# The decoder kernel's last stage: third norm and the gated product's copy ahead of the other copies on ScalarE, the up product's copy two quarters later

## The chip, the cores and the metric

The kernel runs on one core of a Trainium2 chip. The metric is the device time of one execution in microseconds, as the median of several runs. Each profile shows one execution; its span runs from the first to the last instruction.

## The reference

A decoder layer on x of 8 batches x 128 tokens x 512, in three parts, each added to x behind a norm without weights:

```python
x = x + attn(layernorm(x), Wq, Wk, Wv, Wo)
x = x + xattn(layernorm(x), ctx, ctx, Wq, bq, Wk, bk, Wv, bv, proj_k, proj_v, Wm, bm)
x = x + ffn(layernorm(x), A_w, B_w, Wq_w, keys)
```

`attn` has 32 heads over 8 groups of keys and values; each head is half a sliding-window attention and half a gated linear attention. `xattn` has 16 heads of 8 channels, where the 512 columns of one batch attend to 32 projected columns of the context. `ffn` is what this change is about:

```python
q = einsum('bsd,rd->bsr', x, Wq_w)
scores = einsum('bsr,er->bse', q, keys)              # 64 experts
gate = softmax over the 16 largest scores, 0 elsewhere
z = einsum('bsd,nd->bsn', x, A_w)                     # 512 = 64 experts x rank 8
out = einsum('bsn,on->bso', z * gate, B_w) * 2.0
```

## The kernel before, in words

Each engine has its own program, written out by hand, and they meet only in semaphores. An engine executes its instructions in the order written, so an instruction that waits holds back all behind it on that engine. There are eight PSUM banks of 128 x 512 floats.

The first part of the program computes the attention in 64 steps (8 groups of heads by 8 batches). Then comes the last stage, with the loop `for s in range(2, B)`, which stands once in each engine's program (L886 TensorE, L1288 ScalarE, L1713 VectorE, L1907 GpSimd). In it four batches are in work at once: `s` in the cross attention, `fa = s - 2` in the third norm, the router and the begin of the down product, `fb = s - 3` in the end of the down product, its gating and the up product, and `fc = s - 4` in the output. An iteration has four quarters, one for each tile t of 128 columns of the cross attention. Each quarter has the same ring of work for its tile, which sets the beat of the loop:

- TensorE computes the scores (L686, `xscores`) and transposes the probabilities of an earlier tile (L759, `xtranspose`).
- VectorE takes the maximum and subtracts it (L1524, L1529), and sums the exponentials of the tile before (L1604, L1608).
- ScalarE takes the exponential (L1090, `xexp`) and copies the transposed probabilities from the bank `Sp` to `pxT` (L1203, `copy_xt`). The next transposes need that bank empty.
- GpSimd multiplies with the reciprocals (L1876, `xnorm`).

In between lies the rest. At the end of an iteration VectorE adds the cross attention to x (L1612), takes the moments and puts the variance in `ve3` (L1617 to L1625), then computes the gate of `fb` (L1644 to L1649). ScalarE's third norm (`normalise3`, L1180 to L1196) is a chain of eight activations, seven with one element per partition and the last, `h`, with 512. TensorE transposes `h` (L791, `tokens`), ScalarE copies the result (L1224, L1225), and the router's scores (L797) and the down product (L802, L806, L808 with `h3T`) follow. ScalarE's `copy_z` (L1250) copies the finished down product with the gate's reciprocal to `zs`, GpSimd's `gated` (L1884) multiplies it with the gate to `zg`, TensorE transposes that (L835, `turn`), ScalarE copies it (L1243) and VectorE takes its low part (L1655), and the up product follows (L802, L806, L808 with `zgT`). ScalarE's `copy_f` (L1256) copies the up product, times 2, to `fs`, GpSimd's `finish` (L1892) adds x to it into `fin`, and SyncE's queue stores `fin` to memory. The next up product (`begin_up`) waits for `fs`, since it uses the same bank.

The waits that the change touches:

```python
pe.wait_ge(xn_ok, t + 1)      # xtranspose: GpSimd's ex
pe.wait_ge(xt_ok, t)          # xtranspose: the pxT copy of the tile before
act.wait_ge(ve3_ok, b + 1)    # normalise3
act.wait_ge(z_ps, b + 1)      # copy_z: the down product
act.wait_ge(gate_steps, 3 * b + 3)   # copy_z: the gate's reciprocal
pool.wait_ge(fs_ok, b + 1)    # finish
```

In the second quarter TensorE's order is `xscores(s, 1)`, `xtranspose(NT * s - 1)`, `tokens(fa)`, `turn(fb)`, so the transposes at L759 come ahead of those of `h` and `zg`.

Of the kernel before, what the change touches and what calls it, by code (L numbers as in the profile page):

```python
# [39 lines left out]
NT = HID // P  # L40
# [95 lines left out]
def program(nc, ctx, x, consts, small, ctxT, proj, keysT, Wr, Wq, Wk, Wv, Wo, AT, BT, out):  # L136
# [300 lines left out]
    def spread(ap, n):  # L437
        return ap.unsqueeze(2).broadcast_to([ap.shape[0], ap.shape[1], n])
# [501 lines left out]
    def _(act):  # L940
# [141 lines left out]
        def copy_query(b):  # L1082
            act.wait_ge(qx_ps, b + 1)
            if b >= 2:
                act.wait_ge(xs_ps, NT * (b - 1))
            act.activation(qx[:, b % 2, :], b_query[:, :], ACT.Identity, bias=bq).then_inc(qx_ok, 1)

        def xexp(t):
            act.wait_ge(xsub_ok, t + 1)
            act.activation(ex[:, t % 3, :, :], ex[:, t % 3, :, :], ACT.Exp).then_inc(xexp_ok, 1)  # L1090
# [87 lines left out]
        def normalise3(b):  # L1178
            act.wait_ge(ve3_ok, b + 1)
            act.activation(ln3[:, :], ve3[:, :], ACT.Ln).then_inc(norm3, 1)  # L1180
            act.wait_ge(norm3, 7 * b + 1)
            act.activation(y3[:, :], ln3[:, :], ACT.Exp, scale=-0.5).then_inc(norm3, 1)
            act.wait_ge(norm3, 7 * b + 2)
            act.activation(nta3[:, :], y3[:, :], ACT.Copy, scale=ve3[:, 0:1]).then_inc(norm3, 1)
            act.wait_ge(norm3, 7 * b + 3)
            act.activation(ntb3[:, :], nta3[:, :], ACT.Copy, scale=y3[:, 0:1]).then_inc(norm3, 1)
            act.wait_ge(norm3, 7 * b + 4)
            act.activation(ntc3[:, :], ntb3[:, :], ACT.Identity, scale=-0.5, bias=c15[:, 0:1]).then_inc(norm3, 1)
            act.wait_ge(norm3, 7 * b + 5)
            act.activation(rs3[:, :], y3[:, :], ACT.Copy, scale=ntc3[:, 0:1]).then_inc(norm3, 1)  # L1190
            act.wait_ge(norm3, 7 * b + 6)
            act.activation(shift3[:, :], nm3[:, :], ACT.Copy, scale=rs3[:, 0:1]).then_inc(norm3, 1)
            act.wait_ge(norm3, 7 * b + 7)
            if b:
                act.wait_ge(h3T_ps, b)
            act.activation(h3[:, :], xs[:, b, :], ACT.Identity, scale=rs3[:, 0:1], bias=shift3[:, 0:1]).then_inc(h3_ok, 1)  # L1196

        def copy_xt(b, i):
            t = NT * b + i
            act.wait_ge(xt_ps, t + 1)  # L1200
            if b >= 2:
                act.wait_ge(xv_ps, b - 1)
            act.activation(pxT[:, b % 2, :, i * P:(i + 1) * P], b_turned[:, :].rearrange("p (j n) -> p j n", j=XJ),  # L1203
                           ACT.Copy).then_inc(xt_ok, 1)

        def copy_vT(b):
            act.wait_ge(vbT_ps, b + 1)
            if b >= 2:
                act.wait_ge(xv_ps, b - 1)
            act.activation(vbT[:, b % 2, :], b_query[:, 0:P], ACT.Copy).then_inc(vbT_ok, 1)  # L1210

        def copy_mix(b):
            act.wait_ge(xv_ps, b + 1)
            if b:
                act.wait_ge(wm_ps, b)
            act.activation(xo[:, :], b_mix[:, :], ACT.Copy).then_inc(xo_ok, 1)

        def copy_h3T(b):
            act.wait_ge(h3T_ps, b + 1)
            if 0 < b < END:  # L1220
                act.wait_ge(z_ps, b)
                act.wait_ge(h3T_lo_ok, b)
            turned = b_route[:, :].rearrange("p (c t) -> p c t", c=C)
            act.activation(h3T_hi_of[b][:, :, :], turned, ACT.Copy)  # L1224
            act.activation(h3T_of[b][:, :, :], turned, ACT.Copy).then_inc(h3T_ok, 1)  # L1225

        def copy_router_scores(b):
            act.wait_ge(rs_ps, b + 1)
            if b:
                act.wait_ge(marks, 4 * b - 2)  # L1230
            act.activation(sc[:, :], b_route[:, 0:E_NUM], ACT.Copy).then_inc(sc_ok, 1)

        def exp_router(b):
            act.wait_ge(nt_ok, b + 1)
            if b:
                act.wait_ge(gate_steps, 3 * b - 2)
            act.activation(esc[:, :], sc[:, :], ACT.Exp, bias=ntop[:, 0:1]).then_inc(es_ok, 1)

        def copy_zT(b):
            act.wait_ge(zT_ps, b + 1)  # L1240
            if 0 < b < END:
                act.wait_ge(f_ps, b)
            act.activation(zgT_hi_of[b][:, :, :], z_of[b][:, :].rearrange("p (c t) -> p c t", c=C), ACT.Copy).then_inc(zT_ok, 1)  # L1243

        def copy_z(b):
            act.wait_ge(z_ps, b + 1)
            if b:
                act.wait_ge(zg_ok, b)
            act.wait_ge(gate_steps, 3 * b + 3)
            act.activation(zs[:, :], b_z[:, :], ACT.Copy, scale=grz[:, 0:1]).then_inc(zs_ok, 1)  # L1250

        def copy_f(b):
            act.wait_ge(f_ps, b + 1)
            if b:
                act.wait_ge(fin_ok, b)
            act.activation(fs[:, :], f_of[b][:, :], ACT.Copy, scale=SCALING).then_inc(fs_ok, 1)  # L1256
# [30 lines left out]

        for s in range(2, B):  # L1288
            fa, fb, fc = s - 2, s - 3, s - 4
            copy_xt(s - 1, 2)  # L1290
            if fc >= 0:
                copy_f(fc)
            normalise3(fa)
            xexp(NT * s)
            if fb >= 0:
                copy_z(fb)
            if s < END:
                copy_query(s + 1)

            copy_xt(s - 1, 3)  # L1300
            copy_h3T(fa)
            if fb >= 0:
                copy_zT(fb)
            xexp(NT * s + 1)
            copy_vT(s)

            copy_mix(s - 1)
            copy_xt(s, 0)
            copy_router_scores(fa)
            xexp(NT * s + 2)  # L1310

            copy_xt(s, 1)
            exp_router(fa)
            xexp(NT * s + 3)
# [437 lines left out]
    def _(pool):  # L1752
# [59 lines left out]
        def own_keys(b):  # L1812
            if b >= 2:
                pool.wait_ge(xs_ps, NT * (b - 1))
            pool.tensor_tensor(kbd[:, b % 2, :, :], kvx[:, 0, b, :].unsqueeze(1).broadcast_to([P, XH, XK]),
                               spread(hms[:, :], XK), ALU.mult).then_inc(kbd_ok, 1)
# [44 lines left out]
        def split_up(c):  # L1861
            u = NUMBER["q", KVH + 1, c]
            pool.wait_ge(hi_ok, u + 1)
            pool.tensor_tensor(wq_lo[1][:, c, :], raw[:, u % SLOTS, :], wq_hi[1][:, c, :].bitcast(F32),  # L1864
                               ALU.subtract).then_inc(bt_ok, 1)
# [8 lines left out]
        def xnorm(t):  # L1874
            pool.wait_ge(xrz_ok, t + 1)
            pool.tensor_tensor(ex[:, t % 3, :, :], ex[:, t % 3, :, :], spread(xrz[:, t % 2, :], XK),  # L1876
                               ALU.mult).then_inc(xn_ok, 1)

        def gated(b):
            pool.wait_ge(zs_ok, b + 1)  # L1880
            pool.wait_ge(gate_steps, 3 * b + 1)
            if b:
                pool.wait_ge(zT_ps, b)
            pool.tensor_tensor(zg[:, :].rearrange("p (e r) -> p e r", r=RANK),  # L1884
                               zs[:, :].rearrange("p (e r) -> p e r", r=RANK),
                               spread(gt[:, :], RANK), ALU.mult).then_inc(zg_ok, 1)

        def finish(b):
            pool.wait_ge(fs_ok, b + 1)
            if b >= 2:  # L1890
                pool.wait_ge(stored[b % 2], 16 * (b // 2))
            pool.tensor_tensor(fin[:, b % 2, :], fs[:, :], xs[:, b, :], ALU.add).then_inc(fin_ok, 1)  # L1892
# [14 lines left out]
        for s in range(2, B):  # L1907
            fa, fb, fc = s - 2, s - 3, s - 4
            xnorm(NT * s - 1)
            if fb >= 0:  # L1910
                gated(fb)
            if s == 2:
                split_up(0)

            xnorm(NT * s)
            if fc >= 0:
                finish(fc)
            lo_h3T(fa)
            if s == 2:
                split_up(1)  # L1920

            xnorm(NT * s + 1)
            if s + 1 < B:
                own_keys(s + 1)
            if s == 2:
                split_up(2)

            xnorm(NT * s + 2)
            if s + 1 < B:
                own_values(s + 1)  # L1930
            if s == 2:
                split_up(3)
# [42 lines left out]
```

## Time and profile before

| | |
|---|---|
| median of 3 runs | 889.28 us (889.0 to 891.36) |
| the profiled execution, its own time | 884.26 us |
| its span | 882.5 us |
| TensorE busy | 834.2 us, 95% |
| VectorE busy | 653.7 us, 74% |
| GpSimd busy | 558.1 us, 63% |
| ScalarE busy | 525.0 us, 59% |
| bytes read, written | 28.59 MB, 2.10 MB |

A busy matmul engine is not one at its peak, since matmuls are pipelined and their ends are modelled. Neighbouring rows of ScalarE overlap: an instruction's start comes before the end of the one ahead, so a chain is measured from start to start. The loop of the last stage runs from about 747 to 850 us of the span: the iterations s = 4 to 7 are each 17.5 us long.

### The profile page before, as it was taken

To read this page: it belongs to the slowest core of one execution; us is meant where nothing else is said; L and a number is where in the kernel's file an instruction comes from. 1 tells how busy PE (TensorE), PEld (TensorE's weight loads), DVE (VectorE), ACT (ScalarE), POOL (GpSimd) and SP (SyncE) were. 2 spreads that over 40 slices of the span, in tenths; PEclk is the share of its full clock that TensorE was granted. 3 is DMA by queue.
4 is the path that set the end of the run, shared out by engine and by line. 5 is a ranking of instruction groups with operands and counts; after the bars stand their busy time and mean duration, and the time that the engine had idled before them with its cause. 6 is when DMAs were issued, how large, how long until landed. Compare 5 with 4: busy or idle time off the path is not lost. (4 is left out here: it accounts for less than half of the span.)

```text
span 882.5 us, 15397 instructions
## 1 busy us (share of the span) xinstructions
PE 834.2 (95%) x4956; PEld 684.5 (78%) x4956; DVE 653.7 (74%) x1276; ACT 525.0 (59%) x1386; POOL 558.1 (63%) x557
## 2 busy tenths in 40 slices
PE   4699999999999999999999999999999997899887
PEld 3688888888888888888888888888887864456555
DVE  7646878677777877787778686868787889877743
ACT  2655566566665656565656475756565545765763
POOL 0456766767676767685767685858586734755451
PEclk9999999999999999999999999999999999999999
DMA  7511011111100110011011101010101000000000
GB/s 246 150 35 48 13 50 37 31 29 38 37 25 25 36 38 25 25 36 37 25 27 47 37 13 48 25 37 13 49 1 49 1 1 1 1 13 13 13 25 36
DMA packets 26783, 31.68 MB, mean 36 GB/s; under 512 B 2624, under 2 KB 15168, under 8 KB 26704
## 3 DMA queue, kind: packets, MB, share of 16 engines
q1 hardware_dynamic: 26704, 30.70, 11.6%
q8 instruction: 41, 0.67, 0.3%
q14 instruction: 38, 0.31, 0.1%
HBM read 28.59 MB, written 2.10 MB: 35 GB/s over the span
## 5 line engine op out<-in xcount | busy, mean ns | idle before, releaser
L1764 POOL TENSOR_TENSOR qr<-qs,cst 128x512 f32<-128x512 f32 x64 | 83.1, 1299 | 148.5 <-ACT qs L1040 148.5
L1040 ACT ACTIVATE qs<-bank 128x512 f32<-128x512 f32 x64 | 38.3, 598 | 120.7 <-PE bank L570 120.7
L568 PE MATMUL bank<-wq_hi,hT_hi 128*128 128x512 f32 x256 | 109.5, 428 | 0.0
L1048 ACT ACTIVATE eq<-qs,qmx 128x128 f32<-128x128 f32 x256 | 99.7, 399 | 14.1 <-DVE qmx L1418 14.1
L635 PE MATMUL bank<-wo_hi,oF 128*128 128x512 f32 x256 | 104.6, 408 | 0.0
L570 PE MATMUL bank<-wq_hi,hT_lo 128*128 128x512 f32 x256 | 101.1, 395 | 0.0
L636 PE MATMUL bank<-wo_lo,oF 128*128 128x512 f32 x256 | 100.7, 393 | 0.0
L569 PE MATMUL bank<-wq_lo,hT_hi 128*128 128x512 f32 x256 | 100.1, 391 | 0.0
L1418 DVE TENSOR_REDUCE qmx<-qs 128x4 f32<-128x512 f32 x64 | 43.8, 685 | 74.9 <-ACT qs L1040 74.9
L529 PE MATMUL bank<-wkv_hi,hT_hi 128*128 128x256 f32 x256 | 87.2, 341 | 8.2 <-ACT v L989 3.5
L1757 POOL TENSOR_TENSOR qswap<-qs,cst 128x256 f32<-128x256 f32 x128 | 91.7, 739 | 0.0
L1770 POOL TENSOR_TENSOR qr<-qr,qswap 128x512 f32<-128x512 f32 x64 | 81.6, 1274 | 9.2
L1778 POOL TENSOR_TENSOR pw<-pw,srz 128x384 f32<-128x384 f32 x64 | 53.2, 832 | 49.4 <-DVE srz L1454 49.4
L1066 ACT ACTIVATE ob<-bank 128x512 bf16<-128x512 f32 x64 | 38.2, 597 | 68.4 <-PE bank L625 68.4
L531 PE MATMUL bank<-wkv_hi,hT_lo 128*128 128x256 f32 x256 | 73.3, 286 | 0.0
L610 PEld LDWEIGHTS bank<-qdT,dec 128*128 128x128 f32 x512 | 65.2, 191 | 10.4 <-issue 10.0
L530 PE MATMUL bank<-wkv_lo,hT_hi 128*128 128x256 f32 x256 | 73.2, 286 | 0.0
L1876 POOL TENSOR_TENSOR ex<-ex,xrz 128x512 f32<-128x512 f32 x32 | 34.4, 1075 | 58.2 <-DVE xrz L1608 58.1
L598 PEld LDWEIGHTS bank<-krT,qrT 128*128 128x128 f32 x512 | 65.6, 191 | 3.4 <-ACT qrT L1055 0.6
L625 PE MATMUL bank<-pT,v 128*128 128x512 f32 x128 | 67.4, 609 | 0.3 <-DVE pT L1468 0.3
L610 PE MATMUL bank<-qdT,dec 128*128 128x128 f32 x512 | 67.5, 275 | 0.0
L1774 POOL TENSOR_TENSOR eq<-eq,qrz 128x512 f32<-128x512 f32 x64 | 66.8, 1043 | 0.0
(212 smaller groups left out, 2330.9 us busy)
## 6 DMA issues: line engine op xcount, KB each, us to landing
raw<-in_Wq SPq DMA_DIRECT2D x32, 256.0 KB, 2.8
raw<-in_Wo SPq DMA_DIRECT2D x32, 256.0 KB, 2.7
xs<-in_x SPq DMA_DIRECT2D x8, 256.0 KB, 4.6
raw<-in_Wk SPq DMA_DIRECT2D x16, 128.0 KB, 2.3
raw<-in_Wv SPq DMA_DIRECT2D x16, 128.0 KB, 2.8
ctx_sb<-in_ctxT SPq DMA_DIRECT2D x4, 512.0 KB, 7.1
out_x<-fin SPq DMA_DIRECT2D x8, 256.0 KB, 2.0
raw<-in_AT SPq DMA_DIRECT2D x4, 256.0 KB, 2.6
```

What stands on the lines that cost most here:

```text
L529: pe.matmul(to, hi[c], wkv_hi[:, c, :], start=(c == 0), stop=False)
L531: mm = pe.matmul(to, lo[c], wkv_hi[:, c, :], start=False, stop=(c == C - 1))
L568: pe.matmul(Qp[:, :], hi[c], wq_hi[k % 2][:, c, :], start=(c == 0), stop=False)
L569: pe.matmul(Qp[:, :], hi[c], wq_lo[k % 2][:, c, :], start=False, stop=False)
L570: mm = pe.matmul(Qp[:, :], lo[c], wq_hi[k % 2][:, c, :], start=False, stop=(c == C - 1))
L610: mm = pe.matmul(Lp[:, i * P:(i + 1) * P], dec[:, b, P + LO[i]:P + LO[i] + P], qdT[:, i, :], start=True, stop=True)
L635: pe.matmul(Wp[:, :], oF[:, g, :], wo_hi[k % 2][:, g, :], start=(g == 0), stop=False)
L636: mm = pe.matmul(Wp[:, :], oF[:, g, :], wo_lo[k % 2][:, g, :], start=False, stop=(g == GRP - 1))
L1048: op = act.activation(eq[:, g, :], qs[:, g, :], ACT.Exp, bias=qmx[:, g:g + 1], accum_out=qsm[:, g:g + 1])
L1757: op = pool.tensor_tensor(to[:, :, half], src[:, :, other], sin, ALU.mult)
L1764: pool.tensor_tensor(qr[:, :, :], qs[:, :, :], table(K_COS, GRP), ALU.mult).then_inc(qrope_a, 1)
L1770: pool.tensor_tensor(qr[:, :, :], qr[:, :, :], qswap[:, :, :], ALU.add).then_inc(qrope_ok, 1)
```

## The change

In ScalarE's loop the third norm and `copy_z` come first, then `copy_xt` and `xexp`; `copy_f` moves from the first quarter to the third, behind `copy_mix`. In GpSimd's loop `finish` moves from the second quarter to the third, behind `own_keys`. The order of TensorE, VectorE and SyncE is the same, and no wait is added or removed. The code in front of the loop and behind it is the same.

```diff
--- before.py
+++ after.py
@@ -1287,13 +1287,11 @@
 
         for s in range(2, B):
             fa, fb, fc = s - 2, s - 3, s - 4
-            copy_xt(s - 1, 2)
-            if fc >= 0:
-                copy_f(fc)
             normalise3(fa)
-            xexp(NT * s)
             if fb >= 0:
                 copy_z(fb)
+            copy_xt(s - 1, 2)
+            xexp(NT * s)
             if s < END:
                 copy_query(s + 1)
 
@@ -1305,6 +1303,8 @@
             copy_vT(s)
 
             copy_mix(s - 1)
+            if fc >= 0:
+                copy_f(fc)
             copy_xt(s, 0)
             copy_router_scores(fa)
             xexp(NT * s + 2)
@@ -1913,8 +1913,6 @@
                 split_up(0)
 
             xnorm(NT * s)
-            if fc >= 0:
-                finish(fc)
             lo_h3T(fa)
             if s == 2:
                 split_up(1)
@@ -1922,6 +1920,8 @@
             xnorm(NT * s + 1)
             if s + 1 < B:
                 own_keys(s + 1)
+            if fc >= 0:
+                finish(fc)
             if s == 2:
                 split_up(2)
 
```

ScalarE at the beginning of an iteration (the iterations s = 4 to 7; at s = 3 without `fs`), before:

```order
L1203 ACTIVATE pxT<-bank 128x4x128
L1256 ACTIVATE fs<-bank 128x512
L1180 ACTIVATE ln_115<-ve_114 128x1
L1182 ACTIVATE y_116<-ln_115 128x1
L1184 ACTIVATE nta_117<-y_116,ve_114 128x1
L1186 ACTIVATE ntb_118<-nta_117,y_116 128x1
L1188 ACTIVATE ntc_121<-ntb_118,c_123 128x1
L1190 ACTIVATE rs_119<-y_116,ntc_121 128x1
L1192 ACTIVATE shift_122<-nm_120,rs_119 128x1
L1196 ACTIVATE h_153<-xs,shift_122,rs_119 128x512
L1090 ACTIVATE ex<-ex 128x512
L1250 ACTIVATE zs<-bank,grz 128x512
```

And with the change, the same place:

```order
L1180 ACTIVATE ln_115<-ve_114 128x1
L1182 ACTIVATE y_116<-ln_115 128x1
L1184 ACTIVATE nta_117<-y_116,ve_114 128x1
L1186 ACTIVATE ntb_118<-nta_117,y_116 128x1
L1188 ACTIVATE ntc_121<-ntb_118,c_123 128x1
L1190 ACTIVATE rs_119<-y_116,ntc_121 128x1
L1192 ACTIVATE shift_122<-nm_120,rs_119 128x1
L1196 ACTIVATE h_153<-xs,shift_122,rs_119 128x512
L1250 ACTIVATE zs<-bank,grz 128x512
L1203 ACTIVATE pxT<-bank 128x4x128
L1090 ACTIVATE ex<-ex 128x512
L1086 ACTIVATE qx<-bank,cs 128x512
```

The norm starts the iteration, `zs` follows it at once, and `pxT` and `ex` stand behind `zs`; `fs` is gone from here and stands between `xo` (L1216) and the `pxT` of the third quarter.

GpSimd from the gated product `zg` to `vbd` of the fourth quarter, before:

```order
L1884 TENSOR_TENSOR zg<-zs,gt 128x512
L1876 TENSOR_TENSOR ex<-ex,xrz 128x512
L1892 TENSOR_TENSOR fin<-fs,xs 128x512
L1871 TENSOR_TENSOR h3T_lo<-h3T,h3T_hi 128x512
L1876 TENSOR_TENSOR ex<-ex,xrz 128x512
L1815 TENSOR_TENSOR kbd<-kvx,hms 128x512
L1876 TENSOR_TENSOR ex<-ex,xrz 128x512
L1809 TENSOR_TENSOR vbd<-kvx,cs 128x128
```

And with the change:

```order
L1884 TENSOR_TENSOR zg<-zs,gt 128x512
L1876 TENSOR_TENSOR ex<-ex,xrz 128x512
L1871 TENSOR_TENSOR h3T_lo<-h3T,h3T_hi 128x512
L1876 TENSOR_TENSOR ex<-ex,xrz 128x512
L1815 TENSOR_TENSOR kbd<-kvx,hms 128x512
L1892 TENSOR_TENSOR fin<-fs,xs 128x512
L1876 TENSOR_TENSOR ex<-ex,xrz 128x512
L1809 TENSOR_TENSOR vbd<-kvx,cs 128x128
```

`fin` has moved past `h3T_lo`, one `ex` and `kbd`, and stands now ahead of the `ex` of the fourth quarter.

## Rows read from the trace of the kernel before

**Rows 1.** The page, part 1: busy time of TensorE, its share and its instructions.

```profile
PE 834.2 (95%) x4956; PEld 684.5 (78%) x4956; DVE 653.7 (74%) x1276; ACT 525.0 (59%) x1386; POOL 558.1 (63%) x557
```

**Rows 2.** Waits of TensorE, 747 to 850 us: in total, times, longest.

```profile
PE bank L759 <- POOL ex L1876: 6.3, 8, 2.2
PE bank L835 <- POOL zg L1884: 5.5, 4, 1.4
```

**Rows 3.** Chain of waits, 785 to 825 us: start, length, what.

```profile
799.47 0.59 ACT fs L1256
...
804.03 1.09 POOL zg L1884
...
805.16 0.66 PE bank L835 x4
```

**Rows 4.** Timeline of ScalarE, batch s = 5: start, length, instruction, [idle time before].

```profile
798.97 0.60 ACT L1203 ACTIVATE pxT<-bank 128x512 f32<-128x512 f32 x1 [2.38 <-PE bank L759]
799.47 0.59 ACT L1256 ACTIVATE fs<-bank 128x512 f32<-128x512 f32 x1
799.94 0.20 ACT L1180 ACTIVATE ln<-ve 128x1 f32<-128x1 f32 x1
...
802.05 0.81 ACT L1196 ACTIVATE h<-xs,shift,rs 128x512 f32<-128x512 f32 x1
802.77 0.62 ACT L1090 ACTIVATE ex<-ex 128x512 f32<-128x512 f32 x1
803.29 0.67 ACT L1250 ACTIVATE zs<-bank,grz 128x512 f32<-128x512 f32 x1
803.86 0.67 ACT L1086 ACTIVATE qx<-bank,cs 128x512 f32<-128x512 f32 x1
...
808.46 0.60 ACT L1203 ACTIVATE pxT<-bank 128x512 f32<-128x512 f32 x1 [0.80 <-PE bank L759]
```

**Rows 5.** Timeline of VectorE, batch s = 5.

```profile
798.55 0.15 DVE L1625 TENSOR_SCALAR ve<-mv 128x1 f32<-128x1 f32 x1
798.66 0.23 DVE L1644 SCALAR_TENSOR_TENSOR gt<-sc,esc 128x64 f32<-128x64 f32 x1
```

**Rows 6.** Timeline of TensorE, batch s = 5.

```profile
799.70 1.08 PE L808 MATMUL bank<-wq_hi,h3T_lo 128*128 128x512 f32 x4
...
802.72 0.66 PE L759 MATMUL bank<-cst,ex 128*128 128x128 f32 x4 [0.21 <-POOL ex L1876]
803.21 0.60 PE L791 MATMUL bank<-cst,h 128*128 128x128 f32 x4
805.16 0.66 PE L835 MATMUL bank<-cst,zg 128*128 128x128 f32 x4 [1.36 <-POOL zg L1884]
```

**Rows 7.** Timeline of GpSimd, batch s = 5.

```profile
801.62 1.05 POOL L1876 TENSOR_TENSOR ex<-ex,xrz 128x512 f32<-128x512 f32 x1 [3.32 <-DVE xrz L1608]
...
806.26 1.28 POOL L1892 TENSOR_TENSOR fin<-fs,xs 128x512 f32<-128x512 f32 x1
...
810.39 1.05 POOL L1876 TENSOR_TENSOR ex<-ex,xrz 128x512 f32<-128x512 f32 x1 [1.63 <-DVE xrz L1608]
811.40 1.05 POOL L1815 TENSOR_TENSOR kbd<-kvx,hms 128x512 f32<-128x512 f32 x1
814.36 1.05 POOL L1876 TENSOR_TENSOR ex<-ex,xrz 128x512 f32<-128x512 f32 x1 [1.91 <-DVE xrz L1608]
```

**Rows 8.** Timeline of VectorE, batches s = 2 and 3.

```profile
749.63 0.15 DVE L1625 TENSOR_SCALAR ve<-mv 128x1 f32<-128x1 f32 x1
...
764.28 1.04 DVE L1644 SCALAR_TENSOR_TENSOR gt<-sc,esc 128x64 f32<-128x64 f32 x1
```

**Rows 9.** Timeline of TensorE, batches s = 2 and 3.

```profile
753.17 0.66 PE L759 MATMUL bank<-cst,ex 128*128 128x128 f32 x4
...
769.15 0.66 PE L759 MATMUL bank<-cst,ex 128*128 128x128 f32 x4 [1.24 <-POOL ex L1876]
```

**Rows 10.** Timeline of GpSimd, end of batch s = 2.

```profile
763.95 1.29 POOL L1864 TENSOR_TENSOR wq_lo<-raw,wq_hi 128x512 fp32r<-128x512 f32 x1
```

## The prediction, made before the changed kernel ran

> **What bounds the kernel now.** I read the page first: TensorE is busy for 834.2 us, 95% of the span [rows 1]. So only time in which TensorE stands idle, or work taken off it, can change the end, and this change takes nothing off it. The waits of TensorE in the stretch of the last stage (747 to 850 us, where all edits lie) say where it stands idle: 5.5 us in 4 waits of up to 1.4 us at L835, the transposes of the gated product, for GpSimd's `zg`, and 6.3 us in 8 waits at L759 for GpSimd's `ex` [rows 2]. The four waits at L835 are one in each of the batches s = 4 to 7. The chain of waits shows what ends them: ScalarE's copy of the up product `fs`, the third norm, `zs`, GpSimd's `zg`, the transposes [rows 3]. The reader is to see there that `fs`, which only the output store needs, stands on the path of `zg`. I take the batch s = 5 as the pattern; the others repeat it at 17.5 us.
>
> **ScalarE, part by part (s = 5).** Now the order is `pxT` 798.97, `fs` 799.47, norm from 799.94 to `h` at 802.05, `ex` 802.77, `zs` 803.29 [rows 4]. From the start of the norm to the start of `h` are 2.11 us, from `h` to the next 0.72, from `zs` to the next 0.57, from `pxT` to the next 0.50. Three instructions leave the place ahead of `zs`: `pxT` (0.50), `fs` (0.47), `ex` (0.52). The norm waits for VectorE's `ve3`, which ends at 798.70 [rows 5]; by 0.04 us for the signal it starts at 798.74. I use 0.04 for each signal: `zg` ends at 805.12 and L835 starts at 805.16 [rows 3]. Then `h` is at 800.85, `zs` at 801.57, its end (0.67 us long) at 802.24. It is 1.72 us earlier. The matmuls that `zs` needs (L808, from 799.70 for 1.08 us, end 800.78 [rows 6]) are done 0.8 us before.
>
> **GpSimd.** `zg` comes behind `ex` of L1876 (start 801.62) on its queue; the next instruction there starts 1.01 us after such an `ex` (810.39 to 811.40) [rows 7]. So `zg` starts at 802.63 instead of 804.03 and, at 1.08 us, ends at 803.71. It gains 1.40 us, less than `zs`, because the queue is now the limit.
>
> **TensorE.** The price lies at L759, the transposes of the last quarter but one. They need the turned bank to be emptied by `pxT`, which now stands behind `zs`: it starts at 801.57 + 0.57 = 802.14, takes 0.60, ends at 802.74, and L759 can start at 802.78. Now it starts at 802.72, held by GpSimd's `ex` [rows 6]. That is 0.06 us lost. L791 follows 0.49 us later (802.72 to 803.21), and L835 0.54 us behind that at the earliest (0.60 long, overlapping by 0.06, as idle time 1.36 before 805.16 shows). So L835 starts at 803.81, held by TensorE's own work rather than by `zg` (803.75). **Gain of a batch: 805.16 - 803.81 = 1.35 us.**
>
> **What is late next, looked for behind L835.** `ex` (L1090) starts at 802.14 + 0.50 = 802.64 against 802.77: nothing lost. `qx` follows 0.52 later at 803.16 instead of 803.86, so ScalarE's queue moves up by 0.70 there, TensorE's by 1.35. Behind that queue `pxT` starts at 808.46 after 0.80 us of idle time [rows 4]; the queue is free at 807.66, now at 806.96, and `fs` takes 0.47: this `pxT` starts at 807.43 where TensorE's share would have it at 808.46 - 1.35 = 807.11, 0.3 us late, and ends at 808.03. Nobody waits: the transposes that need it also need GpSimd's `ex` of 810.39 (1.05 long) [rows 7], which ends at 810.09 in the moved time. GpSimd's `fin` (L1892) moves from before `h3T_lo` to behind `kbd`, two quarters later. There GpSimd has `kbd` from 811.40 and its next `ex` at 814.36, 2.96 us; `kbd` takes 1.01 and `fin` 1.28 at most (the length of 806.26) [rows 7], which leaves 0.67 us. The store of the batch starts as much later as `fin` and is waited for only two batches on; it counts nothing. The tail behind the loop keeps its order, and its own waits shift with it.
>
> **The first two batches.** At s = 2 there is no `zs` and no `fs`; only `pxT` and the norm change places. The norm starts at 749.82 (`ve3` starts at 749.63 for 0.15 us [rows 8]), `h` at 751.93, `pxT` at 752.65, its end at 753.25 and L759 at 753.29 instead of 753.17 [rows 9]: 0.1 us lost. At s = 3 L759 waits 1.24 us for GpSimd until 769.15 [rows 9], and L835 follows without a wait; moving `zs` up brings nothing, moving `pxT` back (some 768.4 by the same steps) costs nothing. Zero.
>
> **The sum.** 4 x 1.35 - 0.1 = 5.3 us. Against the profiled execution that is 884.26 - 5.3 = 879.0 us. The median of the runs before is 889.28, 5.0 us above the profiled one, and I set the difference against that: 884.0 us. The start of the norm behind `ve3` is the cost least known. If it takes 0.2 us instead of 0.04, the loss at L759 is 0.22 and the gain of a batch 1.2; if the late `pxT` costs nothing and the remaining idle 0.21 us ahead of L759 went too, it is 1.6. So the forecast alone gives 4 x 1.2 - 0.1 = 4.7 to 6.3 us, or 883.0 to 884.6; since the repeats of the median spread over 2.4 us (889.0 to 891.36), its own range is 882 to 886.
>
> **A rule weighed.** On VectorE the row of the gate (L1644, 128x64 elements) takes 1.04 us at 764.28, 0.81 more than the 0.23 of the batch s = 5 [rows 5], and ends as GpSimd's `wq_lo` (763.95, 1.29 us) does [rows 8, 10]. The Trainium skill, SBUF — State Buffer, section Who interferes with whom, says that a VectorE instruction with two SBUF inputs and a GpSimd instruction that reads SBUF exclude each other for a whole instruction. By that rule, the trace agrees, moving `fin` on GpSimd could cost something even where nobody waits for it; in the sum above `fin` ends before `ex` at 814.36 and the gate runs beside nothing, so both give 5.3 us. It speaks in the second rival.
>
> **Rivals.**
> 1. Half of it goes to L759. `pxT` is now at the end of a chain with no slack: `ve3`, eight activations, `zs`, `pxT`. If each link is 0.08 us longer than read, 11 links give 0.9 us at L759, and a batch gains 0.5 us: 4 x 0.5 - 0.1 = 1.9 us, 887.4. For it speaks the tie of 802.78 to 802.72; against it that the same eight rows already run at these distances in every batch, and nothing in them changes. Chance 0.12 (with everything between a third and no gain that the measurement can tell).
> 2. The slower side: `fin` meets VectorE's chain. The path from the third quarter's scores through VectorE (residual, moments, `ve3`, gate) to L759 has no slack, and L759 ends last there. If `fin` slips by some 3 us from its slot (because `fs` or `kbd` comes late), it stands beside the small instructions that make `ve3`, and pushes `ex` of 814.36 and `vbd` onto the gate. One full wait of `fin` (1.28) and one like the gate's row (0.81) give 2.09 us a batch on that path, 0.74 more than is gained: 4 x 0.74 + 0.1 = 3.1 us slower, 892.4. It decides from 1.35 us of new waiting a batch. Against it: `fs` is ahead of the `pxT` of 807.43 on its queue, and `fin`'s slot opens at 811.40 + 1.01 - 1.35 = 811.06, over 3 us later. Chance 0.04.
> 3. No effect at all: `zs` would stay where it is if it waited for something other than its queue. The rows show no idle time on ScalarE between 798.97 and 803.29, so this could only be a wait for the gate's reciprocal, and the gate starts at 798.66 [rows 5], 2.9 us ahead of the new start of `zs`. 889.3, chance 0.04.
>
> A measurement of this kernel tells about 0.3% (2.7 us) from no change. The forecast has 0.80. **Faster** by over 0.3%: forecast and a little of rival 1, 0.81. **Within** 0.3%: the rest of rivals 1 and 3, 0.14. **Slower**: rival 2 and the spread of the runs, 0.05. The range takes the forecast's own at the low end with a microsecond for the spread, and rival 1 at the high end: 881.0 to 888.0.
>
> **What would show it.** In the profile of the changed kernel the batches 4 to 7 repeat at 16.1 to 16.2 us instead of 17.5; TensorE's wait for `zg` at L835 falls from 5.5 us in 4 waits to under 0.3; L759 starts some 0.06 us later in its batch, and its wait there may be put down to ScalarE's `pxT`; `zs` starts 2.8 us behind the end of `ve3`; `zg` follows `ex` without idle time; the wait for GpSimd's `ex` at L759 of the next quarters stays as it was. It would be wrong if L759 waits over 0.3 us for `pxT`, if the gate on VectorE (0.23 us) is longer in the batches 4 to 7, or if a new wait stands at the router's or the up product's matmuls.

## The result, and the profile after

| | before | changed |
|---|---|---|
| median of the first comparison | 889.02 us (887.71 to 891.36) | 882.77 us (878.07 to 885.11) |
| ratio | | 0.9928 (0.9903 to 0.9952) |
| median of a repeat on another occasion | 888.52 us | 884.25 us |
| ratio of the repeat | | 0.9959 (0.9943 to 0.9976) |
| profiled execution, its span | 884.26, 882.5 us | 879.77, 878.0 us |

The change is faster: 6.25 us in the first comparison (889.02 - 882.77), 4.27 us in the repeat (888.52 - 884.25). The forecast was 5.3.

The page of the changed kernel, its first lines and the clock's row (2.5% of the span each):

```profile
span 878.0 us, 15397 instructions
...
PE 835.1 (95%) x4956; PEld 685.2 (78%) x4956; DVE 653.4 (74%) x1276; ACT 524.6 (60%) x1386; POOL 558.1 (64%) x557
...
PEclk9999999999999999999999999999999999999989
```

TensorE's work is what it was [rows 1]; the span around it is 4.5 us shorter. New is a slice of the clock at 8 near the end.

The waits of TensorE from 768 to 845 us (in total, times, longest), which answer to [rows 2] for the batches s = 4 to 7 and the one ahead of them:

```profile
PE bank L759 <- ACT pxT L1203: 2.3, 4, 1.2
PE bank L759 <- POOL ex L1876: 1.6, 2, 1.2
```

The same stretch of the kernel before:

```profile
PE bank L835 <- POOL zg L1884: 5.5, 4, 1.4
PE bank L759 <- POOL ex L1876: 2.9, 5, 1.2
```

No wait for `zg` is left in the batches. ScalarE's `pxT` has become what L759 waits for in them: 0.35, 0.36 and 0.36 us at s = 4 to 6 and 1.21 at s = 7, where it waited 0.20, 0.21, 0.18 and 1.07 us for GpSimd's `ex` before. The chain of waits of the changed kernel in the batch s = 5 goes the same way (start, length, what):

```profile
798.94 0.14 ACT zs L1250
...
799.51 0.59 ACT pxT L1203
...
800.24 0.63 PE bank L759 x4
800.87 0.44 PE bank L791 x4
801.31 0.48 PE bank L835 x4
```

`fs` and `zg` are gone from it [rows 3]. ScalarE's two instructions lead to L759, and L791 and L835 follow it without a wait. Now ScalarE in that batch, to be read against [rows 4]:

```profile
796.12 0.20 ACT L1180 ACTIVATE ln<-ve 128x1 f32<-128x1 f32 x1 [2.15 <-DVE ve L1625]
...
798.23 0.81 ACT L1196 ACTIVATE h<-xs,shift,rs 128x512 f32<-128x512 f32 x1
798.94 0.67 ACT L1250 ACTIVATE zs<-bank,grz 128x512 f32<-128x512 f32 x1
799.51 0.59 ACT L1203 ACTIVATE pxT<-bank 128x512 f32<-128x512 f32 x1
799.99 0.63 ACT L1090 ACTIVATE ex<-ex 128x512 f32<-128x512 f32 x1
...
804.15 0.66 ACT L1256 ACTIVATE fs<-bank 128x512 f32<-128x512 f32 x1
804.62 0.67 ACT L1203 ACTIVATE pxT<-bank 128x512 f32<-128x512 f32 x1
```

The norm starts at 796.12, 0.04 us behind `ve3`; `zs` follows `h` at once; `fs` stands in the third quarter with no idle time around it. TensorE in the same batch, against [rows 6]:

```profile
798.86 1.02 PE L686 MATMUL bank<-kbd,qx 128*128 128x512 f32 x2
800.24 0.63 PE L759 MATMUL bank<-cst,ex 128*128 128x128 f32 x4 [0.36 <-ACT pxT L1203]
800.71 0.60 PE L791 MATMUL bank<-cst,h 128*128 128x128 f32 x4
801.14 0.65 PE L835 MATMUL bank<-cst,zg 128*128 128x128 f32 x4
```

From the scores L686 to L835 it takes 2.28 us; before, the same scores start at 801.48 and L835 at 805.16, 3.68 us. GpSimd, against [rows 7]:

```profile
798.99 1.05 POOL L1876 TENSOR_TENSOR ex<-ex,xrz 128x512 f32<-128x512 f32 x1 [3.32 <-DVE xrz L1608]
800.00 1.08 POOL L1884 TENSOR_TENSOR zg<-zs,gt 128x512 f32<-128x512 f32 x1
...
808.38 1.29 POOL L1892 TENSOR_TENSOR fin<-fs,xs 128x512 f32<-128x512 f32 x1
810.34 1.05 POOL L1876 TENSOR_TENSOR ex<-ex,xrz 128x512 f32<-128x512 f32 x1 [0.67 <-DVE xrz L1608]
```

`zg` follows `ex` without idle time. `fin` stands behind `kbd`, and the `ex` of the fourth quarter still has 0.67 us of idle time ahead of it.

What a batch takes is the distance of two L835. Before, the one of s = 3 and the one of s = 7:

```profile
770.18 0.66 PE L835 MATMUL bank<-cst,zg 128*128 128x128 f32 x4
...
840.16 0.66 PE L835 MATMUL bank<-cst,zg 128*128 128x128 f32 x4 [1.36 <-POOL zg L1884]
```

And in the changed kernel:

```profile
768.98 0.66 PE L835 MATMUL bank<-cst,zg 128*128 128x128 f32 x4
...
833.29 0.65 PE L835 MATMUL bank<-cst,zg 128*128 128x128 f32 x4
```

That is 69.98 us against 64.31: 17.5 against 16.08 a batch. **The loop gained 5.67 us, and the span only 4.5.** The rest of the account: up to the last matmuls of L610, ahead of the whole stage, the profiled execution was 1.26 us faster (723.04 against 724.30), where the two kernels are the same program (the part on the clock below says where it comes from); from there to L835 of s = 3 it lost 0.06 (45.94 against 45.88); and from L835 of s = 7 to the end it took 44.71 us (878.0 - 833.29) instead of 42.34 (882.5 - 840.16), 2.37 us more. Sum: 1.26 - 0.06 + 5.67 - 2.37 = 4.50.

The tail is where this execution gave something back, and its code is the same in both kernels. The windows of the changed kernel show how (stretch, its length, busy time and count of PE, PEld, DVE, ACT, POOL, then the granted clock as a share of 2.4 GHz, DMA share and GB/s):

```profile
748.00:752.00 4.00, 3.75 (x8) 1.16 (x6) 2.79 (x8) 3.70 (x11) 1.20 (x2) 0.57 0.00 0
752.00:833.00 81.00, 75.97 (x373) 48.98 (x374) 66.64 (x166) 55.25 (x128) 48.10 (x47) 1.00 0.03 11
...
850.00:858.00 8.00, 8.00 (x28) 4.90 (x29) 2.56 (x7) 1.53 (x4) 2.37 (x2) 0.57 0.10 35
```

and of the kernel before:

```profile
748.00:754.00 6.00, 4.88 (x16) 2.28 (x16) 4.59 (x11) 5.76 (x15) 2.94 (x3) 0.72 0.00 0
...
857.00:865.00 8.00, 7.08 (x38) 4.62 (x37) 3.60 (x13) 3.51 (x12) 2.25 (x2) 1.00 0.10 35
```

Both have a low-clock stretch at 748 us, behind a wait of 2.2 us. Only the changed kernel has a second one, from 850 us on, right behind L835 of the tail. TensorE's rows there:

```profile
850.55 1.69 PE L777 MATMUL bank<-pxT,vbT 128*32 128x512 f32 x8
852.17 1.97 PE L797 MATMUL bank<-router,h3T 128*128 128x64 f32 x8
```

L777 has 1.06 us in the loop and L797 1.00 (1.07 and 1.10 in the tail of the kernel before); here they have 1.69 and 1.97.

Between the runs of one kernel, a low mean clock mostly goes with a long span. In 12 runs of the kernel before it is 882.4 us at a mean clock of 0.998 and 885.5 to 888.0 us at 0.988 to 0.992; in the changed kernel it is 876.3 us at 0.998 and 880.3 to 882.4 at 0.990. Between the two profiles of the kernel before, 882.5 and 886.4 us long, 3.87 of the 3.9 us lie ahead of L835 of s = 3 (774.05 against 770.18), and only the longer one shows a low clock at 36 to 48 us. But the recorded clock does not show all of it. In the profile of the kernel before, the 24 matmuls L529 to L531 that start from 16.53 to 21.57 us take 0.41 us each (the first 0.55) and later such matmuls 0.28. They take 0.41 us at a clock of 0.50 in the changed kernel's profile, from 18.09 us on, but here the clock is given as 1.00 (first the matmuls, then the window):

```profile
21.57 0.41 PE L531 MATMUL bank<-wkv_hi,hT_lo 128*128 128x256 f32 x1
23.09 0.28 PE L531 MATMUL bank<-wkv_hi,hT_lo 128*128 128x256 f32 x1
```

```profile
20.00:22.00 2.00, 1.99 (x10) 1.69 (x8) 1.56 (x6) 0.24 (x2) 0.00 (x0) 1.00 1.02 302
```

In the changed kernel's profile some eleven of the 24 ran at full speed (0.28 us), and the next group starts at 21.61 instead of 22.74. That is 1.13 of the 1.26 us that it is ahead in front of the stage, and it has nothing to do with the change. Five of the 14 profiles of this study have slow matmuls at 16 to 22 us at a clock given as 1.00, so their mean clock reads too high.

### The profile page after: what moved, and what is told of

Its sections match the earlier page's. It is cut to its first block and busy times, and to the rows that moved or that the text cites. A ratio compares the mean times of both kernels' runs of the same rounds, so it can differ in the third digit from the quotient of the medians.

```text
span 878.0 us, 15397 instructions
## 1 busy us (share of the span) xinstructions
PE 835.1 (95%) x4956; PEld 685.2 (78%) x4956; DVE 653.4 (74%) x1276; ACT 524.6 (60%) x1386; POOL 558.1 (64%) x557
## 5 line engine op out<-in xcount | busy, mean ns | idle before, releaser
L529 PE MATMUL bank<-wkv_hi,hT_hi 128*128 128x256 f32 x256 | 86.6, 338 | 8.2 <-ACT v L989 3.5
L610 PEld LDWEIGHTS bank<-qdT,dec 128*128 128x128 f32 x512 | 65.2, 191 | 10.4 <-issue 10.0
L531 PE MATMUL bank<-wkv_hi,hT_lo 128*128 128x256 f32 x256 | 72.8, 284 | 0.0
L610 PE MATMUL bank<-qdT,dec 128*128 128x128 f32 x512 | 67.5, 275 | 0.0
```

Source lines behind the costliest of these rows:

```text
L529: pe.matmul(to, hi[c], wkv_hi[:, c, :], start=(c == 0), stop=False)
L531: mm = pe.matmul(to, lo[c], wkv_hi[:, c, :], start=False, stop=(c == C - 1))
L610: mm = pe.matmul(Lp[:, i * P:(i + 1) * P], dec[:, b, P + LO[i]:P + LO[i] + P], qdT[:, i, :], start=True, stop=True)
```

## The experiments

Theory A: the gain is that of the earlier `zs`, where each instruction taken off its queue ahead of it counts by its own length, until the next queue (GpSimd's, then TensorE's own) is the limit; `pxT` is the price and has no slack. Rival B: the up product's copy is all of it. Rival C: `pxT` behind the norm is a loss that the rest just pays. Theory D, formed on the first result: the spread and the lost tail are the clock's, and the clock falls because of TensorE's waits.

In the table "loop" is from L835 of s = 3 to that of s = 7, and "tail" from there to the end of the span, both read from the profile of each kernel as above. The ratio is that to the kernel before on the same occasion, with its 95% interval.

| kernel | a batch | loop | tail | median, ratio |
|---|---|---|---|---|
| before | 17.5 | 69.98 | 42.34 | 889.02 |
| before, again | 17.5 | 70.05 | 42.30 | 888.24, 0.9997 (0.998 to 1.0013) |
| changed | 16.08 | 64.31 | 44.71 | 882.77, 0.9928 |
| changed, again | 16.08 | 64.31 | 43.86 | 884.25, 0.9959 (0.9943 to 0.9976) |
| only `fs` and `fin` moved | 17.0 | 68.10 | 43.77 | 891.43, 1.0014 (0.9994 to 1.0035) |
| only norm and `zs` first | 16.08 once, then 16.47 | 65.48 | 42.33 | 884.96, 0.9959 (0.9944 to 0.9973) |
| `fin` stays | 16.07 to 16.44 | 64.92 | 44.92 | 885.69, 0.9969 (0.9947 to 0.9991) |
| `pxT` ahead of the norm | 16.5 | 65.99 | 43.61 | 886.19, 0.9966 (0.9949 to 0.9983) |
| `pxT` behind `ex` | 16.55 | 66.24 | 42.22 | 885.46, 0.9963 (0.9946 to 0.998) |
| gate later | 16.04, once 16.32 | 64.44 | 44.79 | 882.79, 0.9919 (0.989 to 0.9948) |
| before, filled | 17.5 | 69.96 | 43.36 | 890.69, 1.0034 (1.0007 to 1.006) |
| changed, filled | 16.07, last 16.39 | 64.60 | 43.31 | 883.88, 0.9956 (0.9929 to 0.9983) |
| changed, gate later, filled | 16.04 to 16.34 | 64.75 | 43.39 | 884.02, 0.9949 (0.9924 to 0.9974) |

The loop repeats to 0.1 us between two profiles of a kernel (three kernels were profiled twice), while the medians also hold what happens ahead of the loop and behind it. So the verdicts on the mechanism rest on the loop.

### The two kernels again

> The kernel before, unchanged, against itself. Theory A (the change gains by the earlier zs, 5 to 6 us, and everything else in the spread is TensorE's granted clock): ratio 1.000 within 0.003; the four waits of L835 for zg of 1.36 us are there again; runs with a lower mean clock take longer, and at a mean clock of 0.998 the span is 882.5 us. Rival (the spread of the runs has another cause): the spans do not follow the mean clock.

> The changed kernel again, on the chip of the other three. Theory A: 5.0 to 6.5 us below the kernel before (ratio 0.993 to 0.995), a batch of 16.08 us in the iterations s = 4 to 7. If the low-clock stretch behind the loop (850 to 857 us in the first profile) belongs to the change, it is there again in this profile; if it is chance, it may be missing, and the span is then near 876 us.

Both loops repeated, and the repeat of the changed kernel had a low-clock stretch in the tail again (856 to 862 us at 0.72), a shorter one: 43.86 us for 44.71. The kernel before again had none in the tail.

### Only the up product's copy

```diff
-            normalise3(fa)
-            if fb >= 0:
-                copy_z(fb)
             copy_xt(s - 1, 2)
+            normalise3(fa)
             xexp(NT * s)
+            if fb >= 0:
+                copy_z(fb)
```

(against the changed kernel: `fs` and `fin` stay moved.)

> Only fs and fin move two quarters later; the norm and zs keep their places behind pxT, and ex stays ahead of zs. Theory A: zs starts 0.47 us earlier, L835 waits 0.9 instead of 1.36 us, a batch is 17.0 us: 1.9 us below the kernel before, some 3.5 us above the change. Rival B (the whole gain comes from the up product's copy leaving the path): 5 to 6 us below the kernel before, L835 does not wait.

TensorE in a batch of it:

```profile
805.61 0.65 PE L835 MATMUL bank<-cst,zg 128*128 128x128 f32 x4 [0.92 <-POOL zg L1884]
```

L835 waits 0.92 us instead of 1.36, a batch is 17.0 us, and the loop gains 1.9 us, as theory A had it. Rival B falls. The median did not follow: it is 891.43 us, where 1.9 us below the kernel before was expected. Its runs had a mean clock of 0.984 where the kernel before had 0.990. Another profile of it was taken for that:

> A second profile of the kernel that moves only fs and fin, whose runs mostly took 889 to 891 us at a mean clock of 0.981 to 0.983 where the first profile shows 883.4 us and 0.988. Theory D: in such a run there are one or two low-clock stretches more, behind 740 us or in the loop of the last stage, and the batches are 17.0 us wherever the clock is full. Rival: the batches themselves are longer.

That execution took 889.3 us of span. Its loop is 68.06 us and its tail 43.79, the same as in the first one at 883.4. The 5.9 us lie ahead of L835 of s = 3 (777.45 against 771.53), in code that no kernel of this study changes: 4.2 us of them in the first 50 us and 1.7 us behind 683 us, where only the second profile has a low-clock stretch, at 722 to 726. In the first 50 us the low clock on record adds up to the same in both (about 10 us at half clock); it lies at other places (16 to 20, 30 to 34 and 40 to 44 us in the first, 36 to 40 and 42 to 50 in the second), and the second has slow matmuls at 17 to 22 us besides, where its clock reads 1.00. So the mean clock hardly tells the two apart (0.988 and 0.987), and the expectation that the difference would lie in the last stage was wrong. Whether this kernel gets more of them than others by chance isn't known.

### Only the norm and zs first

```diff
-            copy_xt(s - 1, 2)
-            if fc >= 0:
-                copy_f(fc)
             normalise3(fa)
-            xexp(NT * s)
             if fb >= 0:
                 copy_z(fb)
+            copy_xt(s - 1, 2)
+            if fc >= 0:
+                copy_f(fc)
+            xexp(NT * s)
```

> Norm and zs first, then pxT, with fs right behind it in the first quarter; fin keeps its place on GpSimd. Theory A: L835 does not wait, but ex, qx and the next pxT are 0.47 us later than in the change, so that the mixing matmuls (L777) wait some 0.35 us for pxT: a batch gains 1.05 us, 4.1 us below the kernel before. Rival B (the gain is that of moving the up product's copy): within 1 us of the kernel before.

```profile
808.71 1.06 PE L777 MATMUL bank<-pxT,vbT 128*32 128x512 f32 x8
```

No wait for `zg`; but L777 starts 1.08 us behind L835 (807.63) instead of 0.69 (801.14 to 801.83), because the `pxT` that it needs is `fs` later (its weight load waits 0.28 us for it). The loop gained 4.5 us (4.1 expected): from L835 of s = 3 to that of s = 4, ahead of the first `fs`, it takes 16.08 us as in the change, and 16.47 three times behind it. The order of the norm and `zs` is most of the change; moving `fs` out of that quarter adds 0.39 us in each of those three.

### GpSimd's fin stays in the second quarter

```diff
             xnorm(NT * s)
+            if fc >= 0:
+                finish(fc)
             lo_h3T(fa)
...
-            if fc >= 0:
-                finish(fc)
```

> The change, but fin keeps its old place on GpSimd (second quarter) although fs now comes in the third. Theory A: fin waits for fs, and h3T_lo and the next ex behind it start late: that ex at about 807.35 instead of 806.37, so L759 of the fourth quarter starts 0.65 us late. A batch is 16.7 us instead of 16.08, 2.6 us above the change. Rival (GpSimd has the room anyway, the move of fin was not needed): a batch stays at 16.08 us.

GpSimd in the batch s = 6:

```profile
824.49 1.27 POOL L1892 TENSOR_TENSOR fin<-fs,xs 128x512 f32<-128x512 f32 x1 [1.31 <-ACT fs L1256]
825.73 1.28 POOL L1871 TENSOR_TENSOR h3T_lo<-h3T,h3T_hi 128x512 fp32r<-128x512 f32 x1
826.96 1.05 POOL L1876 TENSOR_TENSOR ex<-ex,xrz 128x512 f32<-128x512 f32 x1
```

and TensorE's L759 of the fourth quarter, and the one of `pxT` behind it:

```profile
828.07 0.66 PE L759 MATMUL bank<-cst,ex 128*128 128x128 f32 x4 [0.52 <-POOL ex L1876]
...
835.97 0.63 PE L759 MATMUL bank<-cst,ex 128*128 128x128 f32 x4 [0.50 <-ACT pxT L1203]
```

`fin` holds up `ex`, and L759 starts 0.52 us late. But the loop lost 0.61 us in all, not 2.6. Much of the lateness is taken in again by the wait for `pxT` that follows (0.50 us here, where the changed kernel waits 1.2 in that batch): as far as the rows show, the chain to `pxT` starts from VectorE, which the late L759 does not hold up. The expectation had added a wait on a path with another in series behind it, and put the same number in every batch. The move of `fin` is needed, for little.

### Where pxT stands

```diff
+            copy_xt(s - 1, 2)
             normalise3(fa)
             if fb >= 0:
                 copy_z(fb)
-            copy_xt(s - 1, 2)
```

> The change with pxT ahead of the norm again (fs stays away, ex stays behind zs). Theory A: L759 goes back to waiting for GpSimd's ex (about 0.14 us earlier), the norm and zs start 0.73 us later, L835 waits 0.35 to 0.4 us: a batch is 16.4 to 16.5 us, 1.5 us above the change. Rival C (pxT behind the norm and zs is a loss that the earlier zs only just pays; the change would be better without it): a batch at or below 16.0 us.

```profile
806.43 0.66 PE L759 MATMUL bank<-cst,ex 128*128 128x128 f32 x4 [0.21 <-POOL ex L1876]
...
807.89 0.66 PE L835 MATMUL bank<-cst,zg 128*128 128x128 f32 x4 [0.37 <-POOL zg L1884]
```

L759 is back at GpSimd's `ex`, L835 waits 0.37 us for `zg`, and the loop is 1.68 us longer (1.5 expected). Rival C falls. The other way:

```diff
-            copy_xt(s - 1, 2)
             xexp(NT * s)
+            copy_xt(s - 1, 2)
```

> The change with pxT one place later still, behind ex. Theory A (since the change, pxT is what L759 waits for, with no slack): L759 starts 0.52 us later in every batch, 16.6 us a batch, and 0.5 us at s = 2 too: 2.6 us above the change. Rival (VectorE's and GpSimd's chain still sets L759, the profile only names pxT): less than 0.2 us a batch.

```profile
809.38 0.63 PE L759 MATMUL bank<-cst,ex 128*128 128x128 f32 x4 [0.88 <-ACT pxT L1203]
```

L759 waits 0.88 us instead of 0.36: the 0.52 us of `ex` one to one. A batch takes 0.47 us more and the loop 1.93 (66.24 - 64.31), where 0.52 a batch was expected. `pxT` has next to no slack where the change puts it, and the change's place is the best of the three.

### The gate later on VectorE

```diff
-            if fb >= 0:
-                choose_gate(fb)
             xmax(NT * s)
             xsum(NT * s - 1)
+            if fb >= 0:
+                choose_gate(fb)
```

> The change with VectorE's gate (L1644 to L1649) behind the maximum and the sum of the next batch's first quarter instead of ahead of them. Theory A: in s = 4 to 7 L759 waits for pxT, so VectorE being 0.6 us earlier brings nothing, 16.08 us a batch (the gate's reciprocal is ready just as zs can start); at s = 3 the gate no longer meets GpSimd's wq_lo (its 1.04 us go back to 0.23), L759 there waits 0.5 instead of 1.25 us: 0.8 us below the change in all. Rival (VectorE's chain is the limit at L759): 0.6 us less a batch, 3 us below the change.

VectorE and TensorE at s = 3:

```profile
768.33 0.16 DVE L1644 SCALAR_TENSOR_TENSOR gt<-sc,esc 128x64 f32<-128x64 f32 x1
```

```profile
770.37 0.63 PE L759 MATMUL bank<-cst,ex 128*128 128x128 f32 x4 [0.60 <-ACT pxT L1203]
```

The gate takes 0.16 us there instead of 1.04 [rows 8], and L759 waits 0.60 us for `pxT` instead of 1.25 for `ex`. From L759 of the quarter ahead to L835 of s = 3 it takes 5.72 us (765.55 to 771.27) instead of 6.49 (762.49 to 768.98): 0.77 us gained, 0.8 expected. In the batches behind it nothing is gained, as theory A had it (16.04 us), and one batch took 16.32 because `zs` started 0.28 us late; no row shows what it waited for, since the gate's reciprocal was done before. Its median is the lowest ratio of all, but its interval holds that of the changed kernel.

### Filler in TensorE's waits

```diff
+        def filler(to, n):
+            for _ in range(n):
+                pe.matmul(to[:, :], wqT, cst[:, 0:HID], start=True, stop=True)
...
             xscores(s, 0)
+            if s == 2:
+                pe.wait_ge(dec_ok, N)
+                filler(b_route, 4)
...
             xscores(s, 1)
+            if s == END:
+                pe.wait_ge(vbT_ok, END)
+                pe.wait_ge(qx_ok, B)
+                filler(b_query, 2)
...
         end_down(END - 2)
+        pe.wait_ge(xsub_ok, NT * B)
+        filler(f_of[END], 2)
         xtranspose(NT * B - 1)
+        filler(f_of[END], 1)
         tokens(END - 1)
+        filler(f_of[END], 2)
         turn(END - 2)
```

> The kernel before with matmuls that compute nothing needed (128x512 floats, 0.43 us each, into a bank that is free) in TensorE's waits: 4 ahead of the first L759 of s = 2 (a wait of 2.2 us), 2 ahead of the one of s = 7 that waits 1.1 to 1.2 us, 5 in the waits of the tail (0.9, 0.6, 1.1 us). Theory D (the low-clock stretches after 740 us come from TensorE's waits there, and the filler takes them away): the granted clock stays 1.00 behind 740 us, the span is 1 to 2 us shorter, the mean clock is 0.994 or higher where it was 0.990. Rival (they come whatever TensorE does there): the same clock, and nothing gained, or a loss where a filler holds up the next transposes.

> The change with the same filler. Theory D: no low-clock stretch behind 740 us; the tail from L835 of s = 7 to the end takes 42.3 us as in the kernel before, instead of 43.9 and 44.7; 3 to 4 us below the change, and 5.7 us below the kernel before with filler, the gain of the loop alone. Rival: the tail stays at 43.6 to 44.9 us in this profile or the gain against the kernel before with filler is 4 us as without it.

> The change with VectorE's gate behind the next batch's first quarter, and the filler. Theory: the gains add: 0.6 us (the wait of L759 at s = 3) below the change with filler, and the fastest of all, some 9 us below the kernel before (ratio 0.990).

The windows of the changed kernel with filler:

```profile
740.00:840.00 100.00, 93.11 (x435) 56.88 (x435) 83.85 (x203) 66.76 (x154) 56.25 (x55) 1.00 0.03 9
840.00:880.00 40.00, 37.27 (x187) 26.28 (x185) 18.34 (x58) 21.08 (x49) 13.89 (x12) 1.00 0.06 20
```

The clock is 1.00 from 740 us to the end, and the same in the other two with filler. Of the eleven profiles without filler, all have a low-clock stretch at s = 2, and seven have one in the tail. So at s = 2 theory D is shown: keeping TensorE at work in that wait keeps the clock. For the tail three profiles are few, since four of eleven had no low clock there without filler either. The Trainium skill, TensorE: Matmul & The Clock Gate, section What's actually happening, says that the clock has two levels and that activity releases the throttle; the trace agrees (windows of 2 us show 0.50 inside a low stretch and 1.00 outside all of them, and with filler there is no low one behind 740 us). But nothing was won, and the expectations on the times failed: the kernel before with filler was to be 1 to 2 us faster and is 2 us slower (890.69 us, ratio 1.0034), the changed one was to be 3 to 4 us below the change and is at 883.88, and with the gate later it was to reach a ratio of 0.990 and has 0.9949. One reason stands in the rows: the filler was too long. TensorE in the tail of the kernel before with filler (L855 is the filler):

```profile
857.57 1.08 PE L808 MATMUL bank<-wq_hi,h3T_lo 128*128 128x512 f32 x4
858.49 1.88 PE L855 MATMUL bank<-cst,cs 128*128 128x512 f32 x4
860.21 0.60 PE L759 MATMUL bank<-cst,ex 128*128 128x128 f32 x4
```

Two fillers take 1.72 us, since a matmul of 512 columns in this type is two rows of 0.43 us each; I had counted one. L759 starts 2.64 us behind L808, where it started 1.97 us behind it without filler (851.90 to 853.87). The tail is 43.3 us, 1 us above the undisturbed 42.3, and in the changed kernel the batch s = 7 lost 0.3. What the filler does give is the comparison of the two kernels at the same clock from 740 us on: 69.96 - 64.60 = 5.36 us in the loop (5.67 without the 0.3 of s = 7) and 5.6 us between the profiled spans (889.2 - 883.6). Between the medians it is 6.8 us (890.69 - 883.88); the loop does not account for the rest.

## Why the prediction was right, point by point

- **ScalarE.** The norm 0.04 us behind `ve3`, `h` 2.11 later, `zs` 0.71, `pxT` 0.57, `ex` 0.48, `zs` 2.86 us behind the end of `ve3`: as worked out.
- **GpSimd.** `zg` 1.01 us behind the start of `ex`, held by its queue: as worked out. It ends at 801.08 and L835 starts at 801.14, so `zg` and TensorE's own order were nearly level as the limit, as in the sum (803.75 and 803.81). `fin` behind `kbd` left the 0.67 us of idle time that the sum had.
- **TensorE, the price at L759.** Under-sized: 0.06 us forecast, 0.14 measured (L686 to L759 1.38 us against 1.24). The term that was mis-sized is the signal of 0.04 us, read between GpSimd and TensorE and used for every wait: L759 starts 0.14 us behind the end of `pxT` (799.51 + 0.59 = 800.10 to 800.24) and 0.15 at s = 2. It is not ScalarE as such: L777 starts 0.05 us behind the end of a `pxT` (808.66 to 808.71 with only norm and `zs` first), and L791 0.05 us behind that of `h` in the tail (855.06 to 855.11 in the kernel before). What sets L759 apart is that it waits for `pxT` to empty its bank, and does not read it; why that takes longer is open.
- **TensorE, L791 to L835.** Over-sized: 0.54 us forecast, 0.43 measured. The 0.54 came from the idle time that the row of before states; without a wait ahead of them the two follow closer. The two errors nearly cancel: 1.42 us a batch instead of 1.35, 5.67 - 0.06 us instead of 5.3.
- **A sign of being wrong that came true.** The prediction named a wait of over 0.3 us at L759 for `pxT`; it is 0.36 at s = 5. The bound was set too close: the row of before already had 0.21 us of idle time there, and the sum's own 0.06 on top makes 0.27. What was lost against the kernel before is 0.14 us, and the gain of a batch was still above the forecast. Of the good signs, the batch of 16.08 us is just under the 16.1 to 16.2 named, and `zs` stands 2.86 us behind `ve3` (2.8 named).
- **What is late next.** The third quarter's `pxT` came 0.2 us late against TensorE (0.3 forecast), and nobody waited. The gate stayed at 0.23 us, so rival 2 did not occur. Rival 1 was right in kind (the chain to `pxT` has no slack) and had the wrong size: 0.08 us more, not 0.9.
- **s = 2 and 3.** 0.1 forecast, 0.06 measured, which is less than the 0.1 us to which two profiles agree.
- **Not in the forecast:** the clock in the tail took back 1.5 to 2.4 us in both profiles of the changed kernel. It fits the repeat's 4.3 us (5.7 - 1.5), but one run of its eleven was profiled, so this is not shown. The sum spoke of the loop alone; that the medians came out at 6.3 and 4.3 us, on both sides of it and inside the range, is in part luck.

What stays open is whether the change makes the tail's low-clock stretch more likely. Both profiles of it have one and neither of the kernel before; but two other orders with short batches have none, TensorE's rows in the tail are the same in all of them up to where the clock falls, and nothing tried here moved the tail in time alone.

## What to carry to other kernels

On an engine that runs in order, put first what feeds the longest chain (norm, copy, another engine's product, TensorE), and what only feeds an output last: `fs` cost 0.47 us a batch for a store that nobody waited for. A gain of this kind is the least of the slacks behind it (by the sum ScalarE gave 1.72 us, GpSimd's queue 1.40 and TensorE's own order 1.35; 1.42 a batch came out), so follow it engine by engine until one is full; the instruction that was pushed back is then the next limit, nearly one to one.

Split each profile at fixed instructions (ahead of the stage, loop, tail) before comparing: the loop repeated to 0.1 us where the runs of one kernel differ by up to 6 us.

## What the runs showed of the hardware

- TensorE's granted clock fell to half behind sparse stretches: in all eleven profiles without filler behind a wait of 2.2 us with several others near it (at 748 to 764 us), and in seven of the eleven behind waits of 0.9, 0.6 and 1.1 us within 4 us in the tail. The other four have the same waits there and kept the clock. It never fell in the batches, where single waits of 1.36 us stood among dense work. In the tail it made L797 1.97 us long, where the kernel before has 1.10.
- It falls in some executions and not in others of one kernel: 12 runs of the kernel before have one span of 882.4 us, at a mean clock of 0.998, and a median of 886.4 at 0.991. It explains much of the spread, but the recorded clock missed slow matmuls at 16 to 22 us in five of 14 profiles.
- Matmuls that read a result of ScalarE or GpSimd start 0.04 to 0.06 us behind its end. L759, which waits for ScalarE's `pxT` to empty the bank that it writes, starts 0.14 to 0.15 us behind it.
